# First attention in a new order with eight discarded bfloat16 products a tile, and the last attention rebuilt

**Profile.** The page is one execution under the profiler, slowest core; times in us unless marked ns, Lnnn a source line. Parts: engine busy times, 40 slices in busy tenths (PEclk is TensorE's granted clock), DMA queues, the critical chain, the costliest instruction groups (busy, mean ns, idle before and its releaser), DMA issues.

```text
span 3290.8 us, 67548 instructions
## 1 busy us (share of the span) xinstructions
PE 2732.3 (83%) x22988; PEld 2042.3 (62%) x22988; DVE 2160.2 (66%) x4154; ACT 1732.5 (53%) x4285; POOL 199.2 (6%) x395
## 2 busy tenths in 40 slices
PE   2778778787787758997999979998577888699998
PEld 1555556555555545666999966664244455599997
DVE  5888888888888867885111138887666666633333
ACT  2555555655556416774434437771277777344443
POOL 0000000000000001112000001110000000100000
PEclk9777878788787769997999999998799888699999
DMA  2000000000000000000000000000000000000001
GB/s 82 2 2 2 2 2 2 2 2 2 2 2 2 1 0 8 9 9 14 14 7 13 6 2 8 9 8 0 3 5 5 5 5 4 7 10 10 12 10 29
DMA packets 36851, 26.11 MB, mean 8 GB/s; under 512 B 7744, under 2 KB 32832, under 8 KB 36672
## 3 DMA queue, kind: packets, MB, share of 16 engines
q1 hardware_dynamic: 36800, 25.45, 2.6%
HBM read 23.34 MB, written 2.10 MB: 8 GB/s over the span
## 4 chain that ended last, share of the span: by engine, by line
PE 62%; ACT 15%; DVE 14%; issue 7%; DVEq 1%; SPq 1%; DMA 0%; ACTq 0%
PE pb L858 14%; PE pb L847 11%; ACT attention_space L984 9%; PE pb L598 6%; PE pb L588 4%; PE pb L567 3%; PE pb L620 3%; PE pb L611 3%; PE pb L532 2%; PE pb L636 2%; DVE attention_space L1317 2%; DVE attention_space L1314 2%; DVE nmax L1328 2%; PE pb L542 2%; PE pb L579 2%
## 5 line engine op out<-in xcount | busy, mean ns | idle before, releaser
L984 ACT ACTIVATE attention_space<-pb,nmax 128x128 f32<-128x128 f32 x2048 | 570.6, 402 | 194.9 <-DVE nmax L1336 124.0
L1667 DVE SCALAR_TENSOR_TENSOR X<-pb,expert_space,X 128x128 f32<-128x128 f32 x768 | 216.5, 344 | 585.5 <-PE pb L858 584.8
L1176 ACT ACTIVATE expert_space<-pb,expert_space 128x512 f32<-128x512 f32 x512 | 323.8, 686 | 469.1 <-PE pb L847 446.3
L858 PEld LDWEIGHTS pb<-expert_space 128*128 128x128 f32 x4096 | 484.6, 192 | 32.5 <-DVE X L1667 18.6
L858 PE MATMUL pb<-expert_space 128*128 128x128 f32 x4096 | 486.0, 276 | 18.3 <-ACT expert_space L1176 18.2
L598 PE MATMUL pb<-cst,attention_space 128*128 128x128 f32 x2048 | 393.4, 326 | 110.8 <-ACT attention_space L984 106.7
L1280 DVE COPY_PREDICATED attention_space<-attention_space 128x1552 f32<-128x1552 uint8 (+2 forms) x192 | 441.0, 2297 | 8.3 <-DVE attention_space L1271 2.6
L598 PEld LDWEIGHTS pb<-cst,attention_space 128*128 128x128 f32 x2048 | 264.2, 163 | 246.9 <-ACT attention_space L984 168.6
L847 PE MATMUL pb<-XTs,w1s 128*128 128x512 f32 x1536 | 396.8, 403 | 1.0 <-POOL w1s L444 1.0
L847 PEld LDWEIGHTS pb<-XTs,w1s 128*128 128x128 f32 x1536 | 278.2, 190 | 52.9 <-issue 1.9
L992 ACT COPY attention_space<-pb 128x512 f32<-128x512 f32 x352 | 209.0, 594 | 67.5 <-PE pb L598 64.8
(11 more groups left out here) (216 smaller groups left out, 3995.6 us busy)
## 6 DMA issues: line engine op xcount, KB each, us to landing
ctxb<-ctx_t SPq DMA_DIRECT2D x128, 64.0 KB, 1.7
expert_space<-f_w SPq DMA_DIRECT2D x16, 256.0 KB, 2.7
expert_space<-f_w SPq DMA_DIRECT2D x32, 128.0 KB, 2.1
out<-X SPq DMA_DIRECT2D x1, 2048.0 KB, 8.7
wat<-attn_w SPq DMA_DIRECT2D x1, 1024.0 KB
attention_space<-iota_in SPq DMA_DIRECT2D x1, 516.0 KB
wf<-f_w SPq DMA_DIRECT2D x1, 512.0 KB
hide<-mask_b SPq DMA_DIRECT2D x1, 512.0 KB
```

What stands on the lines that cost most here:

```text
L858: m = nc.tensor.matmul(pbank[4 + g % Y_BANKS][:, t * D:(t + 1) * D], hT[g % 2][:, c, t * S:(t + 1) * S], w2b[p][:, c * 128:(c + 1) * 128], ...
L984: e = nc.scalar.activation(prob[:, h, :], src, ACT.Exp, bias=nmax[:, h:h + 1])
L1176: nc.scalar.activation(hT[g % 2][:, c, :], pbank[(g * nch + c) % H_BANKS][:, :], ACT.Gelu, bias=b1b[p][:, c:c + 1]).then_inc(e_gelu, 1)
L1667: a = V.scalar_tensor_tensor(X[:, b, :], pbank[4 + g % Y_BANKS][:, t * D:(t + 1) * D], WGT[:, bass.ds(2 * pair + (b * n + p), 1)], X[:, b, ...
```

**Timings so far.**

| | before |
|---|---|
| time, median of 3 runs | 3291.43 us |
| the profiled execution's own time | 3292.57 us |
| its span | 3290.8 us |
| TensorE busy | 2732.3 us (83%) |
| VectorE busy | 2160.2 us (66%) |
| ScalarE busy | 1732.5 us (53%) |
| GpSimd busy | 199.2 us (6%) |
| DMA, mean | 8 GB/s |

**Task.**

```python
# layer 0 attention; q = layernorm(x), k = v = ctx
logits = einsum('bhqd,bhkd->bhqk', Q, K) / sqrt(8)
gates  = sigmoid(logits)
pos    = minimum(flip(cumsum(flip(gates))), 63)      # position of each key, per query and head
li     = einsum('bhqd,dn->bhqn', Q, pos_emb)         # 64 table values per query and head
cope   = take(li, ceil(pos)) * w + take(li, floor(pos)) * (1 - w),  w = pos - floor(pos)
x = x + softmax(logits + cope) @ V @ Wo.T + bo
# layer 3 attention
q, k = layernorm8(x_n @ Wq), layernorm8(ctx @ Wk)    # over the 8 values of a head, gain and bias
x = x + softmax(q * sqrt(8) @ k.T) @ v @ Wp + bp
```

**Patch.** First attention: TensorE's order of a tile becomes slopes, scores, transposed base terms, base product (before: transposed base terms first); VectorE makes the slope terms ahead of the base terms, and normalises tokens two tiles ahead, behind the maxima. The projections of the next tile move out of the place behind the base product to the end of the body, one tile further ahead. Eight bfloat16 products of 128x512, whose result nobody reads, stand behind the base product. The sigmoid becomes a tanh of half the argument, and its constant part one bfloat16 product of 128x512 per bank more in `positions`; ScalarE copies the next heads out ahead of the exponentials.

Last attention: it takes the order of the masked ones. The mean over a head is taken out of the weights once; the root comes from an integer seed and three Newton steps on GpSimd (12 dependent operations of 128x32); gain and bias move into ScalarE's copies out of PSUM; the keys are expanded by GpSimd (128x512). A second copy of the context (`ctxv`) is loaded for the values.

```diff
 SHIFTS = [6, 8, 9, 10, 11, 12]
-CHANGE, TERMS, SLOPED = 13, 14, 15
+SLOPED, CHANGE, TERMS = 13, 14, 15
 FRONT = 15
+BUSY = 8
 BACK = 1
-VECTOR_TURNS = {1: (0, 1), 2: (0, 1), 3: (0,)}
-DEVIATIONS = 2
-QK_VAR, QK_STEPS = 5, 9
+QK_STEPS = 6
+ROOT_STEPS = 12
+ROOT_SEED = 1597463007.0
...
+                def roots(k):
+                    def step(n, ins):
+                        ins.then_inc(root_step, 1)
+                        pool.wait_ge(root_step, ROOT_STEPS * k + n)
+                    pool.wait_ge(qk_step, QK_STEPS * (k + 1))
+                    y, h, t = (qk_t[:, i, :] for i in (1, 2, 3))
+                    for i in range(3):
+                        step(4 * i + 1, pool.tensor_tensor(t, y, y, ALU.mult))
+                        step(4 * i + 2, pool.tensor_tensor(t, t, h, ALU.mult))
+                        step(4 * i + 3, pool.tensor_tensor(t, t, threehalves[:], ALU.add))
+                        step(4 * i + 4, pool.tensor_tensor(y, y, t, ALU.mult))
+                def expand_keys(k):
+                    pool.wait_ge(kl_ready, k + 1)
+                    pool.wait_ge(s_mm[QUADS - 1], n0 + k)
+                    pool.tensor_tensor(k4, kl[:].unsqueeze(1).broadcast_to([128, QH, S]),
+                                       smask[:, l, :].unsqueeze(2).broadcast_to([128, QH, S]), ALU.mult).then_inc(k4_ready, 1)
...
+                    roots(0)
+                    expand_keys(0)
+                    roots(1)
                     spread_v(0)
-                    with pool.Fori(0, B - 1) as k:
-                        bias_x(k)
+                    expand_keys(1)
+                    bias_x(0)
+                    with pool.Fori(0, B - 2) as k:
+                        roots(k + 2)
                         spread_v(k + 1)
+                        expand_keys(k + 2)
+                        bias_x(k + 1)
+                    spread_v(B - 1)
...
+                    if follows(l, k):
+                        pe.wait_ge(pos_ready, QUADS * k)
...
+                        nc.tensor.matmul(pbank[r], onesb[:], trib16[:].unsqueeze(1).broadcast_to([128, QH, S]),
+                                         start=True, stop=False)
                         for j in range(QH):
-                            m = nc.tensor.matmul(pbank[r][:, j * S:(j + 1) * S], gateT[:, QH * r + j, :], tri2[:],
-                                                 start=True, stop=True)
+                            m = nc.tensor.matmul(pbank[r][:, j * S:(j + 1) * S], gateT[:, QH * r + j, :], tri,
+                                                 start=False, stop=(j == QH - 1))
...
+                def keep_busy():
+                    for _ in range(BUSY):
+                        nc.tensor.matmul(pbank[4], onesb[:], trib16[:].unsqueeze(1).broadcast_to([128, QH, S]),
+                                         start=True, stop=True)
...
                     prepare(0)
+                    turned_scores(0, 0)
                     tables(0)
-                    turned_scores(0, 0)
                     positions(0)
-                    def body(k, p, first=False, more=True):
+                    prepare(1)
+                    def body(k, p, first=False, more=2):
 
                         if not first:
-                            turn_terms(k - 1)
                             add_slopes(k - 1)
                             scores_again(k - 1, 1 - p)
+                            turn_terms(k - 1)
                             add_base(k - 1)
-                        if more:
-                            prepare(k + 1)
-                        if not first:
+                            keep_busy()
                             for r in range(QUADS):
                                 turn(k - 1, r)
                         if more:
...
                             positions(k + 1)
                         if not first:
                             project(k - 1)
+                        if more > 1:
+                            prepare(k + 2)
...
+                    def plain_scores(k):
+                        pe.wait_ge(q_ready, n0 + k + 1)
+                        pe.wait_ge(k4_ready, n0 + k + 1)
                         for r in range(QUADS):
-                            turn(k, r)
-                            if r == 1 and left > 1:
-                                project_qk(k + 2)
-                                if l < 3:
-                                    project_v(k + 2)
-                            if left > 0:
-                                scores(k + 1, r)
-                            if r == 0 and left > 1:
-                                turn_tokens(k + 2)
-                            if r == 0 and not first:
-                                project(k - 1)
-                        outputs(k)
-                        if l == 3 and left > 1:
-                            project_v(k + 2)
-                        denominators(k)
-                    body(0, first=True)
-                    with pe.Fori(1, B - 2) as k:
+                            pe.wait_ge(exp_done[r], n0 + k)
+                        for r in range(QUADS):
+                            q = slice(32 * r, 32 * r + 32)
+                            nc.tensor.matmul(pbank[r], qT[q, :], k4[q, :, :].rearrange("p j s -> p (j s)"),
+                                             start=True, stop=True).then_inc(s_mm[r], 1)
+                    def turn_tokens6(k):
+                        pe.wait_ge(xn_ready, n0 + k + 1)
+                        if follows(0, k, 2):
+                            pe.wait_ge(kl_ready, k - 1)
+                            pe.wait_ge(vst_ready, n0 + k - 1)
+                        nc.tensor.transpose(p_xT, xb[:], ident).then_inc(xT_mm, 1)
+                    def token_heads(k):
+                        pe.wait_ge(xT_copied, n0 + k + 1)
+                        pe.wait_ge(ctx_in, 16 * (n0 + k + 1))
+                        nc.tensor.matmul(p_qk7[:, 0:128], xbT[:], wq(l, 0), start=True, stop=True)
+                        nc.tensor.matmul(p_qk7[:, 128:256], ctxb[:], wq(l, 1), start=True, stop=True).then_inc(qkv_mm, 1)
+                    def turn_heads(k, more=True):
+                        pe.wait_ge(qk_scaled, k + 1)
+                        pe.wait_ge(ctxv_in, 16 * (k + 1))
+                        if more:
+                            pe.wait_ge(xT_copied, n0 + k + 2)
+                        nc.tensor.transpose(p_q, qk_n[:, 0:128], ident)
+                        nc.tensor.transpose(p_k, qk_n[:, 128:256], ident)
+                        nc.tensor.matmul(p_v, ctxv[:], wq(l, 2), start=True, stop=True).then_inc(qkT_mm, 1)
+                    turn_tokens6(0)
+                    token_heads(0)
+                    pe.wait_ge(xT_copied, n0 + 1)
+                    turn_tokens6(1)
+                    turn_heads(0)
+                    token_heads(1)
+                    def body(k, left=5, first=False):
+                        if left > 1:
+                            plain_scores(k + 1)
+                        if left > 3:
+                            turn_tokens6(k + 3)
+                        if not first:
+                            pe.wait_ge(qk_step, QK_STEPS * ((min(k + 3, B) if isinstance(k, int) else k + 3) - 1) + 1)
+                            outputs(k)
+                            denominators(k)
+                        if left > 1:
+                            turn(k + 1, 0)
+                        if left > 2:
+                            turn_heads(k + 2, left > 3)
+                        if left > 1:
+                            turn(k + 1, 1)
+                        if not first:
+                            project7(k)
+                        if left > 3:
+                            token_heads(k + 3)
+                        if left > 1:
+                            turn(k + 1, 2)
+                            turn(k + 1, 3)
...
-                def head_deviations(k):
-                    act.wait_ge(qk_step, QK_STEPS * k + QK_VAR)
-                    nc.scalar.activation(qk_t[:, 2, :], qk_t[:, 1, :], ACT.Sqrt).then_inc(qk_rooted, 1)
+                def leave_both(k):
+                    act.wait_ge(qkT_mm, k + 1)
+                    act.wait_ge(s_mm[QUADS - 1], n0 + k)
+                    nc.scalar.activation(qT, p_q, ACT.Identity, bias=lngb[:, 1:2], scale=lngb[:, 0:1]).then_inc(q_ready, 1)
+                    if follows(0, k):
+                        act.wait_ge(k4_ready, n0 + k)
+                    nc.scalar.activation(kl[:], p_k, ACT.Identity, bias=lngb[:, 1:2], scale=lngb[:, 0:1]).then_inc(kl_ready, 1)
...
-                                             ACT.Sigmoid).then_inc(sig_done, 1)
+                                             ACT.Tanh, scale=0.5).then_inc(sig_done, 1)
...
-                    def ahead(k, p):
-                        leave_heads(k, p)
-                        gates(k)
-                        leave_values(k, p)
-                        slopes(k, p)
-                        keep_positions(k, p)
```

(203 more changed lines are left out.)

108 lines of the change are left out of this document (34 added, 74 removed).

**Predicted.** The prediction took VectorE's own work to set the first attention's tile at 31.5 us and expected 9.8 us in the last, with VectorE at some 8.5 us. 3291 - 83 - 109 = 3099 us, range 3050 to 3165 us.

**Effect.** New time over old: 0.9335, so faster.

| | before | after |
|---|---|---|
| time, median | 3291.89 us (4 runs) | 3071.82 us (4 runs, 3070.99 to 3075.94) |
| span of the profiled execution | 3290.8 us | 3068.8 us |
| TensorE busy | 2732.3 us | 2607.1 us |
| VectorE busy | 2160.2 us | 2114.1 us |
| ScalarE busy | 1732.5 us | 1530.3 us |

The ratio of the times is 0.9335, with a 95% interval of 0.9319 to 0.9352: 220 us less. One of the five executions of a later experiment, the kernel before with the discarded products alone, took 5314.4 us at a mean granted clock of 0.481, and its ratio leaves that one out. The span is 222.0 us shorter, and the reciprocal of the denominators, once a tile and attention, shows where.

A forecast was written before the change was run, and what follows sets the result against it.

The forecast's parts named there:

- forecast 83 us: First attention: a tile goes from 34.1 to 31.5 us, 2.6 us less over 32 tiles, 83 us in all.
- a tile of 31.5 us: First attention: VectorE's own 29.7 us, some 1.3 us of semaphore gaps and a short wait for the base product.
- The discarded products: First attention: eight discarded and four other bfloat16 products, about 3 us, lie in TensorE's idle time and should lift the clock.
- forecast 109 us: Last attention: a tile goes from 13.2 to 9.8 us, 3.4 us less over 32 tiles, 109 us in all.
- the new tile 9.8 us: Last attention: VectorE has some 8.5 us, ScalarE loses its table loads, order of the masked attention; 9.8 us a tile expected.
- the lost table loads: Last attention: ScalarE loses its table loads, counted towards the 9.8 us tile without a size of their own.
- GpSimd's chain of root operations: Last attention: GpSimd's root chain, some 4 to 5 us by estimate, is hidden a tile ahead.
- The tile before: Last attention of the kernel before: 250 / 19 = 13.2 us a tile, the base of the 3.4 us gain.
- The forecast's rival: TensorE holds the first attention at 36 us a tile, GpSimd the last at 13 us: 3345 us; chance of slower 0.03.

**Why the prediction was right in its total and wrong in its parts.**

The forecast was 3099 us, 3050 to 3165; 3072 us was measured. The gain was 220 us where 192 were forecast, from an estimate 17 us too high in one stage and 49 us too low in the other. The two errors offset each other in part, and the larger gain came by a way that the forecast did not name, so that the total fell into the range is in part luck.

**First attention, forecast 83 us, measured 65.5 us.** The forecast said that TensorE would add slopes and scores while VectorE makes the base terms, that VectorE would no longer wait for the denominators, and that its own work would then set a tile of 31.5 us. That mechanism held: ahead of the reciprocal of the denominators VectorE had waited 64.9 us over 28 tiles and waits no more there; it is busy 93% where it was 87%, 29.7 us a tile as forecast. What was mis-sized: the tile takes 31.82 us in the mean, and it took 33.95 us and not 34.1 us before, since the last two were shorter, so 2.13 us a tile are gained instead of 2.6. VectorE still waits 44.2 us over 30 tiles, 1.5 us each, for the base product; before it was 35.5 us over 28, 1.3 us each.

**The discarded products.** The forecast had them lift the clock, without a share of the gain. Without them the changed kernel took 3086.9 us, so they are worth 15 us of the 220; put alone into the kernel before they gave 9 us. The 15 us are the distance of two patterns of the clock: without the products all four executions took 3085 to 3088 us; with them, in the kernel with the square root back on ScalarE, one took 3088.9 us and three 3074 to 3076. The rest of the change in the first attention gives the other 1.7 us a tile.

**The tanh, which the forecast did not count.** With tanh in place of sigmoid, ScalarE's two table loads of 1.28 us a tile, 55 in 28 tiles, became one in the whole stretch, and ScalarE's busy time there fell from 550.0 to 496.5 us of 950. How much of the 1.7 us is this and how much the new order, no run shows.

**Last attention, forecast 109 us, measured 157.6 us.** Here the step that failed is the one that named the source. The forecast summed what VectorE and ScalarE lose (gain and bias, the mean, a reciprocal, the table loads) and called the new tile 9.8 us because VectorE would have 8.5 us. The tile takes 9.05 us in the steady loop, and VectorE has 172.48 / 200 x 9.05 = 7.8 us. The forecast also had nothing for the time ahead of the first tile's reciprocal, where 17.3 of the 157.6 us lie. The larger part of the gain lies on TensorE, which the forecast took from its busy share and didn't look into. The old order issued the four score products of a tile one at a time between the transposes, 4.5 us a tile; the new one issues them one behind the other on four row groups, 1.14 us. With all of them put on one row group (every group of heads then gets the scores of the first), and everything else as in the changed kernel, the kernel took 3181.0 us and the stage lost 103.5 us of its 157.6 us again. That the four products run beside each other is the main cause of the measured outcome. The 103.5 us include the clock, which was 1.00 and fell to 0.78 in that run.

The Trainium skill, "TensorE: Matmul & The Clock Gate", section "Measured speedup vs the span model", states 3.07 times for four products of 32 rows and 512 columns packed on four row groups. This case comes close: in the same order, at full clock, 3.67 us on one row group and 1.14 us on four, 3.2 times. The mean on one row group, 4.3 us, is 3.8 times as long, with part of it at half clock.

**The order is needed for it.** Putting the four products together in the old order made the kernel 55 us slower (3347.3 us): the outputs then waited 5.7 us a tile for ScalarE's copy of the transposed probabilities, which stands behind the next exponentials. The new order does outputs and denominators of the last tile while VectorE takes the maxima of the next.

**Table loads and root.** The forecast counted the lost table loads as part of the gain. With the square root and its two loads a tile back on ScalarE, in the new order, the kernel took 3075.2 us, 3.4 us more. Taking the loads out of the old order (a copy in place of the root) made it slower, 3323.2 us: two of three tiles were shorter, the third ran at half clock for 16 us. So the loads of the last attention are no part of its gain worth naming. The forecast also called GpSimd's chain of root operations hidden a tile ahead. It isn't: VectorE waits 1.0 us a tile for it, and the loop of a tile closes over it.

**The tile before.** The forecast had 250 / 19 = 13.2 us, a count in a window that cut tiles at both ends; the distance of neighbouring tiles is 13.7 us in the steady loop and 13.45 us in the mean of all. That is 8 to 16 us of the miss.

**What stays open.** With the score products on one row group the last attention is still 54 us shorter than before, 45 of them in its tiles. The new order, the VectorE operations that went, and the earlier start of the first tiles share that; no run parts them. Nor does a run part what the four products cost in time from what they do to the clock. The forecast's rival, in which TensorE and GpSimd hold both stages back, did not occur.

**What to carry to other kernels.**

Products that use only 32 rows of the array are cheap if those on different row groups stand directly behind each other: look for the same instruction whose busy time a tile is the count times its length, and ask what was put between. Moving them together pays only if the other engines' orders let the rest go on meanwhile; regrouped alone, here, they cost 55 us. Take a tile's length from neighbouring starts of one instruction, not from a count in a window, and treat the removal of work from a stage in which TensorE's clock already falls at times (0.91 in the mean in the old last attention) as uncertain in sign.

**What the runs showed of the hardware that was not expected.**

- Less work made a stage longer. Without two table loads of 1.28 us a tile, the old last attention went from 13.45 to 14.39 us a tile, because every third tile had a clock of 0.56; TensorE was at 0.50 for 16 us while it was busy all the time.
- The same code has two patterns of the clock. The first attention of the changed kernel took 31.82 us a tile in one profiled run and 32.27 us in that of the kernel whose last attention alone differs, 14 us in all.
- The idle time between the discarded products, behind the base product, and the transposes doesn't by itself fix the clock: TensorE sat idle 1.83 us there in the tiles at 550 us and at 614 us of the changed kernel, and the clock fell to 0.50 in the first and stayed at 1.00 in the second, as these rows of the timeline and stretches of it show.

```profile
550.73 0.66 PE L644 MATMUL pb<-cst,attention_space 128*128 128x128 f32 x4 [1.83 <-ACT attention_space L1085]
615.15 0.66 PE L644 MATMUL pb<-cst,attention_space 128*128 128x128 f32 x4 [1.83 <-ACT attention_space L1085]
...
549.00:553.00 4.00, 1.31 (x8) 0.84 (x8) 3.80 (x7) 3.46 (x13) 0.00 (x0) 1.00 0.00 0
554.00:560.00 6.00, 5.20 (x52) 3.21 (x56) 5.91 (x5) 3.79 (x9) 0.02 (x1) 0.50 0.00 0
...
615.00:620.00 5.00, 2.75 (x20) 1.88 (x24) 4.91 (x5) 4.73 (x17) 0.00 (x0) 1.00 0.00 0
```

- One operation of 128x128 on GpSimd took between 0.453 and 2.787 us in the changed kernel. One of 2.75 us stands beside a predicated copy of VectorE of 2.50 us:

```profile
622.10 2.50 DVE L1364 COPY_PREDICATED attention_space<-attention_space 128x2032 f32<-128x2032 uint8 x1
...
622.13 2.75 POOL L413 TENSOR_TENSOR v<-vst,rows 128x128 f32<-128x128 f32 x1 [17.94 <-PE pb L657]
```

The Trainium skill, "GPSIMD Engine Reference", section "8. Key points", says that GpSimd shares its SBUF interfaces with VectorE and contends with some of its instructions. These two rows are in line with it; that the sharing is the reason was not tried.
